# Expert tiles in pairs: float32r parts for gate and up, and both output products of a pair behind the next pair

### What is the reference?

```python
x = x + attn(layernorm(x))                       # 16 heads, window 32
h = layernorm(x)
probs = softmax(h @ w_router)                    # 8 columns, 7 experts
topk_vals, topk_idx = top_k(probs, 2)            # only the first choice is used
for each token, expert e = topk_idx[0] (none if e == 7):
    routed = ALPHA * topk_vals[0] * ((h @ w_up[e]) * silu(h @ w_gate[e])) @ w_down[e]
shared = (h @ ws_up * silu(h @ ws_gate)) @ ws_down       # hidden size 512
out = x + routed + shared
```

### Which lines change?

Up to 32 tiles are now taken in 16 pairs of one expert: the sorted list is laid out with the whole pairs of all experts in front and the odd tiles from the back. A pair has 256 tokens. ScalarE copies the weights and the tokens of a pair to float32r high parts; VectorE subtracts to get the low parts of the weights (and of the first three pairs' tokens, GpSimd of the later ones); TensorE makes three products of 256 columns for each of the eight blocks of gate and up. Both output products of a pair come in one run behind gate and up of the next pair. The last six tiles are done one by one as before, out of weights that ScalarE has copied. In the attention, the copies of the first queries and keys are divided between ScalarE and VectorE, the second batch's norm goes another way, some statistics are taken later, and the mask products of the scores come ahead of their waits. Near the end of the attention one copy of the projected rows moves behind a transposed batch. The places of the last two batches' rows are worked out first and those of the others later.

The diff, cut to its core:

```diff
+    PAIR = 2 * P
+    NPAIR = (MT - (NE - 1)) // 2
+    PAIRED = 2 * NPAIR
+    TO_PAIR = 1.5 * 2.0**23 * PAIR
+    BY_DVE = 3
...
+            def low_tokens(s):
+
+                pool.wait_ge(xT_hi_ready, s + 1)
+                slot = s % 2
+                pool.tensor_tensor(
+                    xT_lo[:, slot, :], xT[:, slot, :], xT_hi[:, slot, :].bitcast(f32), ALU.subtract
+                ).then_inc(xT_lo_by_pool, 1)
+
             for i in range(MT):
+                s, t = divmod(i, 2)
+                if t == 1 and s + BY_DVE < NPAIR:
+                    low_tokens(s + BY_DVE)
                 write(i, i % RING)
             for r in range(RING):
...
             def evict_k(n, odd):
-                act.wait_ge(k_done, n + 1)
-                if n > 0:
+                if n == 0:
+                    act.wait_ge(half_k_done, 1)
+                else:
...
-            evict_q(0, 0, first=True)
+            act.wait_ge(zeros_ready, 2)
+            nc.scalar.copy(Kx[:, 1, HPG // 2 :, :], Kx[:, 1, 0 : HPG // 2, :]).then_inc(zeros_ready, 1)
...
-                if p >= NP - 2:
+                if p == NP - 1:
                     evict_proj(p - 1)
...
             turned_batch(2)
+            evict_proj(NP - 3)
             turned_batch(3)
...
-            def take_weights(s, r):
+                    act.wait_ge(h_done, B * NC - 1 + k)
+                nc.scalar.activation(sg[:, k % 2, :], psS[:, k % 2, 512:], ACT.Silu).then_inc(esilu_done, 1)
+
+            def weights_of(i):
 
                 _, starts = nc.values_load_multi_w_load_instructions(
-                    tile_at[0:1, s : s + 1], engines=[mybir.EngineType.Activation], min_val=0, max_val=(NE - 1) * HID
+                    tile_at[0:1, i : i + 1], engines=[mybir.EngineType.Activation], min_val=0, max_val=(NE - 1) * HID
                 )
-                if r >= TAKEN:
-                    act.wait_ge(eu_done, s - (TAKEN - 1))
-                nc.scalar.copy(taken[:, r % TAKEN, 0, :], gate_flat[:, bass.ds(starts[0], HID)]).then_inc(w_taken, 1)
-                nc.scalar.copy(taken[:, r % TAKEN, 1, :], up_flat[:, bass.ds(starts[0], HID)]).then_inc(w_taken, 1)
+                return w_flat[:, :, bass.ds(starts[0], HID)]
+
+            def high_weights(s):
+                w = weights_of(2 * s)
+                if s >= 2:
+                    act.wait_ge(eu_done, 2 * s - 2)
+                nc.scalar.copy(taken_parts[:, s % 2, 0, :, :], w).then_inc(w_hi_ready, 1)
+
+            def high_tokens(s):
+                act.wait_ge(xT_ready, s + 1)
+                if s >= 2:
+                    act.wait_ge(eu_done, 2 * s - 2)
+                nc.scalar.copy(xT_hi[:, s % 2, :], xT[:, s % 2, :]).then_inc(xT_hi_ready, 1)
+
+            def take_weights(i):
+
+                w = weights_of(i)
+                act.wait_ge(eu_done, last_reader(i - PLACES) + 1)
+                nc.scalar.copy(taken[:, i % PLACES, :, :], w).then_inc(w_taken, 1)
 
             act.wait_ge(tile_at_ready, 1)
             act.wait_ge(experts_in[0], 16 * NE)
             act.wait_ge(experts_in[1], 16)
-            for s in range(TAKEN - 1):
-                take_weights(s, s)
-            for c in range(NC):
+            high_weights(0)
+            high_weights(1)
+            for c in range(NC - 1):
                 shared_silu(B - 1, c)
-            for s in range(MT):
-                if s + TAKEN - 1 < MT:
-                    take_weights(s + TAKEN - 1, s + TAKEN - 1)
-                expert_silu(s, s)
+            high_tokens(0)
+            shared_silu(B - 1, NC - 1)
+            high_tokens(1)
+            for k in range(MT):
+                expert_silu(k)
+                if k < PAIRED:
+                    s, t = divmod(k, 2)
+                    if t == 1 and s + 2 < NPAIR:
+                        high_weights(s + 2)
+                        high_tokens(s + 2)
+                if k == PAIRED - 3:
+                    take_weights(PAIRED)
+                    take_weights(PAIRED + 1)
+                elif PAIRED - 2 < k < MT - PLACES + 1:
+                    take_weights(k + PLACES - 1)
 
...
+            def second_half_keys(lo, hi):
+                dve.wait_ge(k_done, 1)
+                dve.wait_ge(bk_of_ready, 1)
+                for h in range(lo, hi):
+                    last = nc.vector.tensor_scalar(
+                        Kx[:, 0, h, BLK + T // 2 :], psO[:, 0, 0 : T // 2], head_of[:, h : h + 1], bk_of[:, h : h + 1], ALU.mult, ALU.add
+                    )
+                return last
+
+            second_half_keys(0, HPG // 2)
+            dve.wait_ge(q_done, 1)
+            nc.vector.tensor_scalar(Qx[:, 0, :], psA[:, :], bqk_sb[:, 0:1], None, ALU.add).then_inc(q_ready, 1)
+            second_half_keys(HPG // 2, HPG).then_inc(first_k_ready, 1)
...
-                if 1 < p < NP - 1:
+                if p > 1:
                     moments_after(p - 2)
                 if p > 0:
                     output(p - 1)
                 else:
-                    input_stats(3, stats1_done)
+                    input_stats(2, stats1_done)
                 turn_probs(p, 0)
                 turn_probs(p, 1)
+                if p == 0:
+                    input_stats(3, stats1_done)
                 if p + 4 < B:
                     input_stats(p + 4, stats1_done)
-                if p >= NP - 2:
+                if p == NP - 1:
                     moments_after(p - 1)
...
+            def place_late():
+                find_odd_rows(LATE_TILES)
+                place_tokens(LATE_TILES)
+                late = pos[:, LATE_TILES]
                 then(nc.vector.tensor_scalar(half_pos[:, 0, :], late, 2.0, None, ALU.mult))
                 then(nc.vector.tensor_scalar(half_pos[:, 1, :], late, 2.0, 1.0, ALU.mult, ALU.add))
-                then(nc.vector.tensor_copy(half_pos_u[:, :, :], half_pos[:, :, :]))
-                nc.vector.tensor_copy(pos_u[:, :], pos[:, :]).then_inc(pos_ready, 1)
+                nc.vector.tensor_copy(half_pos_u[:, :, :], half_pos[:, :, :]).then_inc(half_pos_ready, 1)
+
+            def place_early():
+                place_tokens(EARLY_TILES)
+                nc.vector.tensor_copy(pos_u[:, :], pos[:, EARLY_TILES]).then_inc(pos_ready, 1)
 
...
+            def turn_tokens(s):
+                dve.wait_ge(pair_in[s % 2], 16 * NJ * (s // 2 + 1))
+                if s >= 2 and s - 2 < BY_DVE:
+                    dve.wait_ge(xT_lo_by_dve, s - 1)
+                elif s >= 2:
+                    dve.wait_ge(xT_lo_by_pool, s - 1 - BY_DVE)
+                nc.vector.transpose(
+                    xT[:, s % 2, :], xs[:, s % 2, :, :].rearrange("p b d -> p (b d)")
+                ).then_inc(xT_ready, 1)
+
...
+            def low_tokens(s):
+                dve.wait_ge(xT_hi_ready, s + 1)
+                slot = s % 2
+                nc.vector.tensor_tensor(
+                    xT_lo[:, slot, :], xT[:, slot, :], xT_hi[:, slot, :].bitcast(f32), ALU.subtract
+                ).then_inc(xT_lo_by_dve, 1)
+
+            def low_weights(s):
+                _, starts = nc.values_load_multi_w_load_instructions(
+                    tile_at[0:1, 2 * s : 2 * s + 1], engines=[mybir.EngineType.DVE], min_val=0, max_val=(NE - 1) * HID
+                )
+                dve.wait_ge(w_hi_ready, s + 1)
+                slot = s % 2
+                nc.vector.tensor_tensor(
+                    taken_parts[:, slot, 1, :, :], w_flat[:, :, bass.ds(starts[0], HID)],
+                    taken_parts[:, slot, 0, :, :].bitcast(f32), ALU.subtract,
+                ).then_inc(w_lo_ready, 1)
 
...
+            dve.wait_ge(tile_at_ready, 1)
+            low_weights(0)
+            low_weights(1)
             shared_hidden(B - 1, 0)
             shared_residual(B - 2)
-            for c in range(1, NC - 1):
-                shared_hidden(B - 1, c)
-            expert_x(0, 0)
-            expert_x(1, 1)
+            shared_hidden(B - 1, 1)
+            turn_tokens(0)
+            shared_hidden(B - 1, 2)
+            low_tokens(0)
             shared_hidden(B - 1, NC - 1)
-
+            turn_tokens(1)
+            low_tokens(1)
+
+            def expert_hidden(k):
+                dve.wait_ge(eu_done, k + 1)
+                dve.wait_ge(esilu_done, k + 1)
+                if k >= PLACES:
+                    dve.wait_ge(ey_done, last_reader(k - PLACES) + 1)
+                nc.vector.tensor_tensor(
+                    hs[:, k % PLACES, :], psS[:, k % 2, 0:512], sg[:, k % 2, :], ALU.mult
+                ).then_inc(eh_done, 1)
+
...
+            made = 0
+            for k in range(MT):
+                s, t = divmod(k, 2)
+                expert_hidden(k)
+                if k < 2:
+                    last_base(2 * k)
+                    last_base(2 * k + 1)
+                ready = k - LAG if k <= PAIRED else k - 2
+                while made <= ready:
+                    expert_output(made, made)
+                    made += 1
+                if t == 0 and s + 2 < NPAIR:
```

(217 more changed lines are left out.)

140 lines of the change are left out of this document (73 added, 67 removed).

### What did one profiled run look like?

How to read it: one execution, slowest core, us unless ns; L and a number is a source line. 1 busy time by engine, 2 the same in 40 slices (tenths; PEclk the granted TensorE clock), 3 DMA queues, 4 the chain that set the end, 5 groups by cost and what they waited for, 6 DMA issues and landing times. The chain is left out here.

```text
span 338.0 us, 12333 instructions
## 1 busy us (share of the span) xinstructions
PE 308.4 (91%) x4962; PEld 255.8 (76%) x4962; DVE 203.8 (60%) x418; ACT 162.7 (48%) x268; POOL 161.2 (48%) x263
## 2 busy tenths in 40 slices
PE   8899999899899978999933899999899999999996
PEld 8546656575665756788822788899899999999995
DVE  6798998798789968859310344342443444445442
ACT  4354544445355745927200122442766666666640
POOL 7898676434238619301776044445133343333354
PEclk9999999999999999999967699999999999999999
DMA  7952232413233230796123011133233344334340
GB/s 200 353 143 57 79 73 71 111 46 102 56 91 72 83 86 4 308 359 163 58 88 112 0 66 64 48 66 71 51 70 67 72 81 77 62 73 82 73 99 10
DMA packets 53529, 32.49 MB, mean 96 GB/s; under 512 B 26448, under 2 KB 47700, under 8 KB 53474
## 3 DMA queue, kind: packets, MB, share of 16 engines
q1 hardware_dynamic: 48992, 23.18, 28.0%
q0 software_dynamic: 2880, 6.43, 5.4%
q10 hardware_dynamic: 1602, 2.10, 1.9%
HBM read 13.72 MB, written 11.95 MB: 76 GB/s over the span
## 5 line engine op out<-in xcount | busy, mean ns | idle before, releaser
L640 POOL DMA_INDIRECT out<-y,xn_base x38 | 37.4, 983 | 63.6 <-DVE y L1220 62.6
L1210 DVE TENSOR_TENSOR Pr<-psS,PT 128x512 f32<-128x512 f32 x38 | 26.3, 692 | 46.4 <-issue 23.5
L1035 DVE TENSOR_TENSOR hT<-psS,PT 128x512 f32<-128x512 f32 x32 | 22.3, 697 | 44.3 <-remote 19.7
L724 ACT ACTIVATE Pr<-psS 128x1024 f32<-128x1024 f32 x32 | 32.8, 1026 | 31.0 <-PE psS L1320 31.0
L806 ACT ACTIVATE PT<-psS 128x512 f32<-128x512 f32 x32 | 19.1, 598 | 57.2 <-PE psS L1454 36.8
L1571 PE MATMUL psS<-xT,taken 128*128 128x128 f32 x304 | 40.3, 275 | 0.0
L1577 PE MATMUL psS<-xT,taken 128*128 128x128 f32 x304 | 40.2, 275 | 0.0
L884 DVE TENSOR_REDUCE row_max<-psS 128x16 fp32r<-128x1024 f32 x32 | 37.7, 1218 | 3.3 <-PE psS L1308 3.2
L1571 PEld LDWEIGHTS psS<-xT,taken 128*128 128x128 f32 x304 | 37.1, 192 | 0.4 <-issue 0.3
L939 DVE STREAM_TRANSPOSE PT<-Pr 128x1024 f32<-128x1024 f32 x32 | 37.3, 1205 | 0.0
L839 ACT ACTIVATE PT<-psS 128x512 f32<-128x512 f32 x38 | 22.7, 597 | 30.0 <-PE psS L1571 21.5
(11 more groups left out here) (203 smaller groups left out, 590.5 us busy)
## 6 DMA issues: line engine op xcount, KB each, us to landing
sorted_rows<-pad_rows SPq DMA_DIRECT2D x9, 528.0 KB, 5.2
xn_base<-sorted_rows SPq DMA_DIRECT2D x38, 66.0 KB
xs<-sorted_rows SPq DMA_DIRECT2D x152, 16.0 KB
rows<-in_L_attn_x SPq DMA_DIRECT2D x8, 256.0 KB, 5.9
VD_even<-V SPq DMA_DIRECT2D x28, 72.0 KB
VD_odd<-V SPq DMA_DIRECT2D x28, 72.0 KB
gate_sb<-in_L_ffn_w_gate ACTq DMA_DIRECT2D x1, 1792.0 KB, 11.8
Kx<-K SPq DMA_DIRECT2D x28, 64.0 KB
```

Of the source, the lines that this page charges most:

```text
L640: pool.indirect_dma_start(out=out_list, out_offset=bass.IndirectOffsetOnAxis(tok_u[:, r, :], 0), in_=y[:, r, :], in_offset=None, bounds_ch ...
L724: nc.scalar.activation(Pr[:, half, :], psS[:, half, :], ACT.Exp, scale=SCALE).then_inc(exp_done, 1)
L1210: nc.vector.tensor_tensor(hs[:, r % 2, :], psS[:, r % 2, 0:512], sg[:, r % 2, :], ALU.mult).then_inc(eh_done, 1)
```

### How fast was the old version?

| | us |
|---|---|
| median of 3 runs (340.79 to 341.63) | 340.88 |
| the profiled execution | 339.77 |
| span of its profile | 338.0 |
| TensorE busy | 308.4 (91%) |
| VectorE busy | 203.8 (60%) |
| ScalarE busy | 162.7 (48%) |
| GpSimd busy | 161.2 (48%) |

### What happened to the run time?

The edit saved 3.9% of the run time.

The change took 329.31 us (median of 10 runs, 325.39 to 330.87) against 341.31 us of the kernel before beside it (339.07 to 344.22): a ratio of 0.9611, with a 95% interval from 0.9565 to 0.9657. That is 13.3 us less by the ratio (0.0389 x 341.31) and 12.0 us by the medians; the ratio goes by fast runs alone, and the median and the profiled execution do not. The profiled execution took 330.0 us, in the upper part of its runs; its span is 328.2 us, 9.8 us under the 338.0 of before.

The account below looks back on a forecast made before the run. TensorE was taken as the limit of the expert stage, busy 106.34 of 108 us. The sum 340.9 - 12.2 (pairs) - 1 (front) + 1 (entry) gave about 328.5 us, 8 times in 10 between 322 and 336.

Parts of the forecast that it names:

- 12.2 for the pairs: Expert stage: a pair of tiles takes 4.60 us on TensorE instead of 5.36, so 16 pairs save 12.2 us.
- 1 for the front: Start of the attention: first scores wait behind the query copy on ScalarE; sharing this work may give 1 us.
- 1 for the entry into the pairs: Shared stage into pairs: weight parts queued on VectorE before the last shared products may cost 1 to 2 us.
- The step that could have turned it: Gate and up of a pair: float32r products shrink with their columns, from 0.235 us at 512 to 0.117 at 256.
- The forecast's rival: Pairs: 256-column products, paced by weight load or issue, cost 0.19 us; pair 6.4 us, kernel about 357; slower 0.08.
- VectorE would fit under TensorE: Expert stage: VectorE gets about 4.0 us of work a pair, which fits under TensorE's 4.60 us.
- the output products of a pair in one run give VectorE room: Expert stage: making a pair's output products in one run gives VectorE room under TensorE's pace; no size given.
- VectorE's long waits in the shared stage: The long VectorE wait ending at 171.67 us (6.97 us) can move either way and carries much of the range.

### Why was the prediction right?

The forecast was 328.5 us, with 322 to 336 as its range; the measured time is 329.31. Its sum, 340.9 - 12.2 for the pairs - 1 for the front + 1 for the entry into the pairs, is 328.7, with the low end of the 1 to 2 us given for the entry.

The main cause is the term that carried the sum: one block of gate or up weights for two tiles took four passes of about 0.112 us in plain float32 (the trace has two records for each tile's product, eight of them in 0.90 us), and takes three float32r products of 256 columns, 0.119 us apart, in a pair. Eight blocks make 8 x (4 x 0.112 - 3 x 0.119) = 0.73 us a pair. Forecast were 4.60 us for a pair instead of 5.36 and 12.2 us for 16 pairs; the trace shows 4.63, so 11.7 us, and the whole expert stage got 12.6 us shorter (108.5 to 95.8); where in the stage the other 0.9 us lie was not followed further. With the attention put back as before and only the pairs left, the kernel took 330.16 us, so the rest of the change carries little: about 1.5 us by the ratios (0.9654 and 0.9611), which is within their intervals.

The step that could have turned it was that a product shrinks with its columns down to 256. It does, but that is nearly the end of it: with each product made as two of 128 columns, they started 0.112 us apart and the kernel took 368.41 us. The forecast's rival, that a product of 256 columns does not shrink and costs 0.19 us, was wrong for 256 columns (0.119); its floor exists, but at 0.112 us. The Trainium skill, page "TensorE: Matmul & The Clock Gate", section "LDWEIGHTS (loading the stationary operand)", puts a weight load at its columns divided by 1.2, in ns; for 128 columns that is an estimate of 107 ns. The 0.112 us measured is near it; that the weight load is what sets the floor was not tested.

That VectorE would fit under TensorE also held, though with its waits there is less room than its work alone leaves. Its work in a pair was forecast at 4.0 us against 4.60, and is 3.7 (2 x 0.69 for products, 1.23 for the weight difference, 0.43 for the transpose, 2 x 0.34 for outputs). With one of the three products of each block left out, which is about 0.95 us less of TensorE, a pair still took 4.14 us (the kernel 321.79 us), where VectorE was 87% busy and waited for token loads besides, and GpSimd was 85% busy; which of them was the limit is not shown. With a second transpose in each pair, 0.43 us more of VectorE, the pace stayed at 4.63 us and the kernel took 330.5 us. So the next limit lies about half a microsecond a pair under TensorE's pace.

That the output products of a pair in one run give VectorE room was not borne out: with them made apart, one behind each half of a pair, the kernel took 329.03 us. TensorE waited for VectorE for 1.0 us in all of the expert stage there, and for 1.3 us in the change.

The gain at the front, from sharing the first copies of queries and keys between two engines, was put at 1 us. The stretch from the first transposed batch to the first scores got 1.15 us shorter (4.67 to 3.52), but no gain is to be seen behind the attention: the output products of shared batch 1 start at 154.76 us, and at 154.27 before. This place moves by 3.7 us among six profiles with the new front (153.07 to 156.74), so a gain of 1 us that lasted could not be told there.

The entry into the pairs, with weight parts queued on VectorE before the last shared products, was put at a cost of 1 to 2 us. The entry itself cost nothing: the first pair product starts 0.24 us after the last shared one (227.72 to 227.96). Soon after, at 239.8 and 246.7 us, TensorE waited 1.3 us for VectorE; before the change it waited 1.6 us for VectorE in the expert stage.

VectorE's long waits in the shared stage, about 168 to 188 us, could move either way, and hardly moved: the idle time of TensorE in the three gaps that they leave is 13.5 us, and 12.7 before. After the first gap the granted clock is 0.50, the lower of its two levels (1.2 GHz instead of 2.4), from 176 to 192 us, and from 172 to 180 before; products of 512 columns then start 0.43 us apart in place of 0.235, in both kernels.

So the main mechanism and its size were right, and the closeness of the sum is in part luck: a gain at the front that was not seen and a cost at the entry that did not come were forecast at the same size and cancel.

### What carries over to other kernels?

Count passes of the matrix engine for each block of weights, and not bits of precision: three float32r products for two tiles beat a plain float32 product for each tile only because each then carries 256 columns, and one of 128 is hardly shorter. Look for the number of columns at which a product stops getting shorter before parts are made smaller. When one engine is relieved, work out the next limit with its waits for loads and not by busy time alone: here it lay 0.5 us a pair below, with VectorE 87% and GpSimd 85% busy.

### What did the runs show that was not expected?

While GpSimd issues its long run of scatters into the sorted list, an instruction every 1.27 us, VectorE and ScalarE start 2 to 8 us after all that the profile shows them waiting for, from about 8 us into the run on. When the run was started 12 us later (160.04 to 171.99), the late starts moved with it (VectorE's 18.4 us of waits at 168 to 188 became 28.7 us at 181 to 212), and the kernel took 334.51 us. The run was then 28 scatters long instead of 20, so VectorE's waits come to about the same for each scatter: 0.9 and 1.0 us. That the late starts go with the run was tried by this one move; how a scatter on GpSimd holds up the two other engines is not shown. Only one packet of instructions was loaded in 163 to 193 us of the change, so reloads of the program do not account for the six late starts, three on each engine, by what the trace shows; the cause stays open. Runs of four scatters (216.44 to 220.24) show no such wait.
